# Attention and expert block on eight cores: expert products in turned form, a second output bank, and later query quads copied by ScalarE and multiplied by GpSimd

## Chip, cores and metric

The kernel runs on all 8 cores of one Trainium2 chip. Each core runs the same program on its own queries, and no core talks to another. The metric is the device time of the slowest core, in microseconds, as the median of several executions.

## What is computed

One transformer block in f32 on x of 2 x 1024 tokens with 128 features. Cut to what matters:

```
xn = layernorm(x)
q, k, v from xn: 16 heads of 64; k and v through a latent of 64 values per token
q = q * cos + rotate_half(q) * sin          # the same for k
scores = q k^T / 8, causal; probs = softmax(scores)
attn = (probs v) wo
combine = route(xn): sigmoid gate, 4 groups, best 2 groups, best 4 of 16 experts, weights * 2.5
moe = sum over e of combine[t, e] * (silu(xn up[e]) down[e]);  shared = silu(xn s_up) s_down
out = x + attn + moe + shared
```

## The kernel before

**Who does what.** Cores 0 to 3 take the first sequence and cores 4 to 7 the second; a core has every fourth token as its queries (NQ = 256) and all 1024 tokens as keys. Heads go in four quads of four heads (n = 0 to 3). Queries of a core are cut into 8 chunks of 32, paired short with long, (3,4), (2,5), (1,6), (0,7), so that each pair costs nine blocks of 128 keys. A step u (0 to 15) is one quad with one pair; quads 1 and 3 take the pairs in reverse. Within a step there are two rows r: r = 0 the short chunk, r = 1 the long one.

**A step's path.** TensorE makes the scores in PSUM banks 0 to 4 (`scores`, L416, products in L436). VectorE adds the mask, copies to SBUF and takes the row maximum (`row_max`, L789, L794). ScalarE takes the exponential and the sum (`softmax_exp`, L612, L615). VectorE turns 32x32 blocks (`turn_probs`, L799, L803). SyncE's queue moves the turned blocks to probT (`exchange`, L276, four transfers). Three steps later (LAG = 3) TensorE multiplies by the latents (`weigh`, L444, L459) into an output bank, ScalarE copies that to oT (`copy_output`, L618), TensorE multiplies by the head's mixed matrix into the other half of the same bank (`project`, L464, L469), and ScalarE scales by the reciprocal sums (`scale_rows`, L630). The last two helper calls all have the line of the helper `copy`, L555. GpSimd adds the scaled rows to acc (L1004) from step 4 on; at the end TensorE folds acc and the last two steps' scaled rows onto the expert sums in banks 6 and 7 (`fold_rows`, L522, L524), and VectorE adds x (L907).

**The output bank.** `out_bank(u)` (L117) is bank 5, but bank 0 for step 13 and bank 1 for step 14. `weigh(u)` may not begin before the bank is free, so it waits for the scaled rows of step u - 1 (L454), and for step 15 for those of step 12 (L452).

**The pieces of the next quad.** Quads 1, 2 and 3 are prepared in five pieces between the steps (`pieces_at`, L94; z = 0 queries, z = 1 to 4 keys), each in banks 6 and 7 (PIECE_BANK, two banks), so a piece may not be made before the one ahead has been read. Quad 1 begins at loop position k = -1, quad 2 at k = 2, quad 3 at k = 6. The queries' piece is `project_queries` (L318, L322): four products of 128x256. Then VectorE multiplies it by cosines and sines (`turn_queries`, L746, L753, one instruction of 1024 elements a partition, into prod), GpSimd subtracts the halves (`combine`, L921, L925, into qx), and SyncE's queue makes the swapped copy (`swap_queries`). The key pieces go the same way: `project_keys` (L327, L332), VectorE's `turn_piece` (L766, L777), GpSimd's `make_keys` (L936, L940). `project_piece` (L347) waits on VectorE's counter rope_dve for the piece ahead.

**The experts.** Up products and Silu stand early (L357, L580). Routing is spread over VectorE and GpSimd. At k = 9 and 10 TensorE spreads the weights (`spread`, L476) into banks 7 and 6, and VectorE multiplies them in (`gate`, L866, L869, two in each of the two positions). `expert_down` (L487, L494) then has 20 products of 128x128 in five parts of four at k = 11 to 15, with the hidden values as the fixed operand and the down matrix as the moving one, which sum directly into banks 6 and 7, tokens on the partitions.

**What sets the order.** Every engine has a program written out by hand, with semaphores between them; an engine takes its instructions strictly in that order. The loop positions k are the same on all engines. At a position k TensorE has: scores(k+1), project(k-4), fill(k,0), weigh(k-3), fill(k,1). VectorE has: row_max(k+1,0), fill(k,0), turn_probs(k), fill(k,1), row_max(k+1,1), reciprocals. ScalarE has: fill(k,0), exp(k+1,0), copy_output(k-3), fill(k,1), scale_rows(k-3), exp(k+1,1). A "fill" holds the pieces of the next quad, of the routing and of the experts. For the last positions the order of the waits in `weigh` reads:

```
elif u in (U - 3, U - 2):
    pe.wait_ge(max_done, 2 * (U - 1))
elif u == U - 1:
    pe.wait_ge(scaled_done, 2 * (U - 3))
else:
    pe.wait_ge(scaled_done, 2 * u)
```

Of the kernel before, what the change touches and what calls it, by code (L numbers as in the profile page):

```python
# [13 lines left out]
P = 128  # L14
# [72 lines left out]


def slot_of(n):

    return (0, -2, 4, 12)[n]
# [23 lines left out]


def out_bank(u):  # L117

    return {U - 3: 0, U - 2: 1}.get(u, OUT_BANK)


def block_kernel(nc, xq, xk, wq, wk, w_token, wv, wo, e_up, e_down,
                 c_rope_q, c_rope_k, c_ident, c_mask, c_sel, c_lower, c_fold, out):
    ctx = ExitStack()
    with ctx:
# [49 lines left out]
        top8 = sb("top8", [P, QT, 8])  # L175
        prefix = sb("prefix", [P, 2, QT, PAD + E])
        comb3 = sb("comb3", [P, QT, P], bf16)
        cT = sb("cT", [P, NQ], bf16)
# [20 lines left out]
        def chunk_pair(u):  # L199
# [18 lines left out]
        keys_pool, keys_dve = map(sem, "keys_pool keys_dve".split())  # L218
        in_q = [sem(f"in_q{s}") for s in range(2)]
        in_prob = [sem(f"in_prob{s}") for s in range(SLOTS)]  # L220
        scores_done, max_done, exp_done, rden_done, turn_done = map(
# [4 lines left out]
            sem, "comb_done combT_pe combT_act spread_pe gated".split())  # L226
        fold_pe, final_done, stored = map(sem, "fold_pe final_done stored".split())
        block = ctx.enter_context(nc.Block())
# [73 lines left out]
        def _(pe):  # L302
# [44 lines left out]
            def project_piece(n, z):  # L347
                pe.wait_ge(rope_dve, pieces_before(n, z))
                if z == 0:
                    project_queries(n)  # L350
                else:
                    project_keys(n, (z - 1) // 2, z % 2, PIECE_BANK, slice(0, KHALF))
# [91 lines left out]
            def weigh(u):  # L444
                s = u % SLOTS
                pe.wait_ge(in_prob[s], SWAP * (u // SLOTS + 1))
                if u == 0:
                    pe.wait_ge(mix_act, 4)
                elif u in (U - 3, U - 2):
                    pe.wait_ge(max_done, 2 * (U - 1))  # L450
                elif u == U - 1:
                    pe.wait_ge(scaled_done, 2 * (U - 3))  # L452
                else:
                    pe.wait_ge(scaled_done, 2 * u)  # L454
                for r in range(2):
                    c = STEPS[u][1][r]
                    for kb in range(c + 1):
                        half = slice(LAT * (kb % 2), LAT * (kb % 2) + LAT)
                        last = nc.tensor.matmul(ps[half, out_bank(u), r * P:(r + 1) * P],  # L459
                                                lat[:, TOKEN_BLOCKS.index(kb), :], probT[s][:, :, place(u, r, kb), :], start=(kb < 2), stop=(kb >= c - 1),  # L460
                                                tile_position=(0, LAT * (kb % 2)))
                last.then_inc(pv_done, 1)
# [24 lines left out]
            def expert_down(part):  # L487
                if part == 0:
                    pe.wait_ge(in_down, 16)
                    pe.wait_ge(gated, ECH // 2)  # L490
                products = [(i, c) for i in range(QT) for c in range(CH)]
                size = len(products) // 5
                for i, c in products[part * size:(part + 1) * size]:
                    nc.tensor.matmul(ps[:, 6 + i, 0:D], hid[:, c, i * P:(i + 1) * P], down[:, c, :],  # L494
                                     start=(c == 0), stop=False)

            def fill(u, slot):
# [9 lines left out]
                if (u, slot) == (SPREAD_AT - 1, 1):  # L507
                    pe.wait_ge(rope_dve, pieces_before(QUADS, 0))
                    pe.wait_ge(comb_done, 1)
# [5 lines left out]
                if slot == 0 and u in (SPREAD_AT, SPREAD_AT + 1):  # L515
                    spread(2 * (u - SPREAD_AT))
                    spread(2 * (u - SPREAD_AT) + 1)
                if slot == 1 and u >= U - 5:
                    expert_down(u - U + 5)
# [7 lines left out]
            for k in range(-1, U + LAG + 1):  # L527
                if k + 1 < U:
                    scores(k + 1)
                if U <= k < U + LAG - 1:  # L530
                    weigh(k - LAG)
                    project(k - LAG - 1)
                    continue
                if 0 <= k - LAG - 1 < U:
# [18 lines left out]
        def _(act):  # L553
# [76 lines left out]
            def scale_rows(u):  # L630
# [4 lines left out]
                for r in range(2):  # L635
                    to = scaled[u % 2][:, r, :] if u >= PER_QUAD else acc[:, STEPS[u][1][r], :]
                    col = 2 * u + r
                    copy(to, ps[:, out_bank(u), (2 + r) * D:(3 + r) * D], rden[:, col:col + 1]).then_inc(scaled_done, 1)

            def fill(u, slot):  # L640
                if (u, slot) in ((-1, 1), (0, 1)):
                    mixed(u + 1)
# [4 lines left out]
            for k in range(-1, U + LAG):  # L647
                fill(k, 0)
                if k + 1 < U:
                    softmax_exp(k + 1, 0)  # L650
# [16 lines left out]
        def _(dve):  # L667
# [77 lines left out]

            def turn_queries(n):  # L746
                dve.wait_ge(rope_pe, pieces_before(n, 1))
                if n:
                    dve.wait_ge(rot_done, n)
                else:  # L750
                    dve.wait_ge(in_rope_q, 16)
                halves = ps[:, PIECE_BANK:PIECE_BANK + 2, :].rearrange("p a (t n) -> p a t n", t=2)
# [14 lines left out]
            def turn_piece(n, z):  # L767
                if z == 0:
                    turn_queries(n)
                    return  # L770
# [113 lines left out]

            turn_queries(0)
            for z in range(1, FIRST_PIECES):
# [24 lines left out]
        def _(pool):  # L911
# [9 lines left out]
            def combine(n):  # L921
                pool.wait_ge(rope_dve, pieces_before(n, 1))
                if n >= 2:
# [12 lines left out]
            def make_keys(n, pair):  # L936
                pool.wait_ge(rope_dve, pieces_before(n, 2 * pair + 3))
                if n >= 2:
# [163 lines left out]
```

## Time and profile before

| | |
|---|---|
| runs of the kernel | 122.22, 122.86 and 130.76 us; median 122.86 us |
| the profiled execution | 121.35 us, of which 119.3 us are the span of its slowest core (core 3) |
| spans of the other cores | 116.7 to 118.1 us |
| busy: TensorE, VectorE | 100.1 us (84%), 83.0 us (70%) |
| busy: ScalarE, GpSimd | 54.1 us (45%), 39.2 us (33%) |

The span runs from the first to the last instruction of a core; 2.05 us of the profiled execution lie around it. Times in the rows are microseconds from the start of the span. An f32 product shows as two records of TensorE, so "x8" is four products. Records of TensorE overlap, since its products are pipelined: the chain of work gives the time that a group of them really takes.

### The profile page before, as it was taken

The page shows a single profiled execution, that of the slowest core. Times are in us where ns is not written, and L with a number is a line of the kernel's source. Part 1 is how long each engine was busy: PE and PEld are TensorE (multiplying, and loading weights), DVE is VectorE, ACT ScalarE, POOL GpSimd, SP SyncE. Part 2 cuts the span into 40 slices and gives each one's busy share as a digit, 9 for nine tenths or more (in the row PEclk, how much of TensorE's full clock was granted, in tenths as well). Part 3 has the DMA queues.
Part 4 walks back from the last instruction along what each step waited for, and adds up shares of the span by engine and source line. Part 5 has one row for each costly group of instructions (what it writes and reads, how often), then busy time and mean ns, then how long its engine had stood idle before and what let it go on. Part 6 is the DMA issues. An engine that isn't in the chain of part 4 may idle for free.

```text
span 119.3 us, 3490 instructions; the slowest of 8 cores (116.7 to 119.3 us)
## 1 busy us (share of the span) xinstructions
PE 100.1 (84%) x1386; PEld 62.1 (52%) x1386; DVE 83.0 (70%) x197; ACT 54.1 (45%) x142; POOL 39.2 (33%) x54
## 2 busy tenths in 40 slices
PE   6915998999998867799779999999977979769990
PEld 5704854667443242445447443664574756647760
DVE  0298707574699999999978999959678658740001
ACT  2216224336714522418277182763645661932640
POOL 6000126540307274093720537781121120220220
PEclk9998599999999999999999999999999999999999
DMA  1989999999300757638444572856652846658101
GB/s 48 227 103 344 334 188 295 275 200 350 123 11 0 173 140 177 141 83 228 108 130 104 118 179 63 211 125 145 155 135 74 200 84 156 162 116 233 47 5 44
DMA packets 13888, 17.99 MB, mean 151 GB/s; under 512 B 1968, under 2 KB 10800, under 8 KB 13872
## 3 DMA queue, kind: packets, MB, share of 16 engines
q1 hardware_dynamic: 13440, 17.40, 58.0%
q10 hardware_dynamic: 432, 0.37, 1.3%
q8 instruction: 11, 0.18, 0.6%
q14 instruction: 5, 0.04, 0.1%
HBM read 7.14 MB, written 0.13 MB: 61 GB/s over the span
## 4 chain that ended last, share of the span: by engine, by line
PE 50%; DVE 21%; ACT 10%; issue 9%; DMA 7%; SPq 1%; DVEq 0%; ACTq 0%
PE ps L459 10%; PE ps L436 8%; DMA wq_sb<-wq 7%; PE ps L332 7%; PE ps L469 7%; DVE turned L803 7%; PE ps L322 6%; DVE prod_k L777 6%; ACT prob L615 5%; PE ps L357 5%; PE ps L494 4%; ACT scaled L555 3%; DVE prod L753 3%; DVE prob L794 2%; PE ps L306 1%
## 5 line engine op out<-in xcount | busy, mean ns | idle before, releaser
L615 ACT ACTIVATE prob<-prob,negmax 128x512 f32<-128x512 f32 (+7 forms) x32 | 24.5, 769 | 17.0 <-DVE negmax L794 16.8
L803 DVE STREAM_TRANSPOSE turned<-prob 128x1152 f32<-128x1152 f32 x16 | 22.0, 1373 | 7.0 <-ACT prob L615 6.9
L459 PE MATMUL ps<-probT,lat 128*64 128x128 f32 x288 | 20.7, 278 | 5.4 <-ACT scaled L555 4.5
L794 DVE CUSTOM_DVE_ANT_0 prob<-ps,mask 128x512 f32<-128x512 f32 (+7 forms) x32 | 23.5, 740 | 2.3 <-PE ps L436 2.3
L459 PEld LDWEIGHTS ps<-probT,lat 128*64 128x64 f32 x288 | 17.0, 136 | 11.5 <-issue 11.3
L436 PE MATMUL ps<-kx,qx 64*32 64x384 f32 (+3 forms) x256 | 20.8, 435 | 0.7 <-ACT hid L580 0.5
L332 PE MATMUL ps<-latT,wk_sb 64*64 64x512 f32 (+1 forms) x160 | 17.6, 525 | 3.8 <-DVE prod L753 1.9
L940 POOL TENSOR_TENSOR kx<-prod_k 128x1024 f32<-128x1024 f32 x6 | 14.2, 2374 | 11.9 <-DVE prod_k L777 11.9
L436 PE MATMUL ps<-kx,qx_swap 64*32 64x256 f32 (+3 forms) x224 | 17.4, 413 | 0.0
L1004 POOL TENSOR_TENSOR acc<-acc,scaled 128x256 f32<-128x256 f32 x10 | 7.3, 729 | 28.1 <-ACT scaled L555 28.0
L777 DVE TENSOR_TENSOR prod_k<-ps,rope_k 128x1024 f32<-128x1024 f32 x12 | 14.7, 1223 | 0.9 <-PE ps L332 0.7
L436 PEld LDWEIGHTS ps<-kx,qx 64*32 64x32 f32 x256 | 7.7, 106 | 11.9 <-issue 10.5
L555 ACT ACTIVATE scaled<-ps,rden 128x128 f32<-128x128 f32 x24 | 7.4, 363 | 13.9 <-PE ps L469 12.4
L469 PE MATMUL ps<-mix,oT 128*32 128x128 f32 (+1 forms) x256 | 11.1, 279 | 0.9 <-ACT oT L555 0.9
L925 POOL TENSOR_TENSOR qx<-prod 128x512 f32<-128x512 f32 x4 | 5.1, 1271 | 20.6 <-DVE prod L753 20.6
L322 PE MATMUL ps<-xT,wq_sb 128*128 128x256 f32 x32 | 8.8, 421 | 1.5 <-DMA wq_sb<-wq 1.4
L763 DVE TENSOR_TENSOR prod_k<-ps,rope_k 128x512 f32<-128x512 f32 x8 | 5.2, 686 | 6.6 <-PE ps L332 6.6
L332 PEld LDWEIGHTS ps<-latT,wk_sb 64*64 64x64 f32 x160 | 4.5, 131 | 8.9 <-DVE prod_k L777 3.1
L469 PEld LDWEIGHTS ps<-mix,oT 128*32 128x32 f32 (+1 forms) x256 | 6.1, 108 | 5.5 <-issue 3.0
L555 ACT ACTIVATE oT<-ps 128x256 f32<-128x256 f32 (+2 forms) x20 | 6.2, 329 | 5.4 <-PE ps L459 5.3
L907 DVE TENSOR_TENSOR final<-xin,ps 128x256 f32<-128x256 f32 x1 | 0.4, 422 | 10.7 <-PE ps L524 10.7
L322 PEld LDWEIGHTS ps<-xT,wq_sb 128*128 128x128 f32 x32 | 6.1, 201 | 3.3 <-ACT xT L555 1.6
(103 smaller groups left out, 115.2 us busy)
## 6 DMA issues: line engine op xcount, KB each, us to landing
probT<-turned SPq DMA_DIRECT2D x64, 144.0 KB, 2.8
rope_k<-c_rope_k SPq DMA_DIRECT2D x4, 256.0 KB, 10.6
qx_swap<-qx SPq DMA_DIRECT2D x8, 128.0 KB, 2.9
up<-e_up SPq DMA_DIRECT2D x1, 640.0 KB, 10.4
down<-e_down SPq DMA_DIRECT2D x1, 640.0 KB, 13.5
wq_sb<-wq SPq DMA_DIRECT2D x2, 256.0 KB, 8.9
wk_sb<-wk SPq DMA_DIRECT2D x2, 256.0 KB, 10.4
wv_sb<-wv SPq DMA_DIRECT2D x2, 256.0 KB, 7.3
```

The lines of the kernel that those rows point to most:

```text
L322: last = nc.tensor.matmul(ps[:, PIECE_BANK + pair, t * NQ:(t + 1) * NQ], wq_sb[:, n, pair, t, :], xT[:, 0:NQ], start=True, stop=True)
L332: last = nc.tensor.matmul(ps[to:to + HD, bank + g, 0:tokens.stop - tokens.start], wk_sb[rows, 4 * n + 2 * pair + i, t, :], latT[rows, tokens],
L436: last = nc.tensor.matmul(places[CHUNK * h:CHUNK * (h + 1), at:at + width], (qx, qx_swap)[g][n % 2][row:row + HD, h // 2, c * CHUNK:(c + 1 ...
L459: last = nc.tensor.matmul(ps[half, out_bank(u), r * P:(r + 1) * P], lat[:, TOKEN_BLOCKS.index(kb), :], probT[s][:, :, place(u, r, kb), :], ...
L469: last = nc.tensor.matmul(ps[CHUNK * h:CHUNK * (h + 1), out_bank(u), (2 + r) * D:(3 + r) * D], oT[u % 2][rows, r, CHUNK * h:CHUNK * (h + 1 ...
L555: return nc.scalar.activation(dst, src, ACT.Copy, scale=scale)
L615: nc.scalar.activation(score_sb(u, r), score_sb(u, r), ACT.Exp, bias=negmax[:, col:col + 1], scale=-1.0, accum_out=den[:, col:col + 1]).th ...
L777: nc.vector.tensor_tensor(prod_k[pair][:, t].rearrange("p g (h n) -> p g h n", h=2), ps[:, PIECE_BANK:PIECE_BANK + 2, :].rearrange("p g (h ...
L794: nc.vector.tensor_tensor_reduce(score_sb(u, r), score_ps(u, r), score_mask(u, r), -HD ** -0.5, 3e38, ALU.add, ALU.min, accum_out=negmax[: ...
L803: nc.vector.transpose(turned[u % SLOTS][:].rearrange("p b i n -> p i b n"), prob[u % 2][:].rearrange("p (i b n) -> p i b n", i=BLOCKS, b=4 ...
L940: nc.gpsimd.tensor_tensor(kx[n % 2][:, pair], prod_k[pair][:, 0], prod_k[pair][:, 1], ALU.subtract).then_inc(keys_pool, 1)
L1004: nc.gpsimd.tensor_tensor(chunk_pair(u), chunk_pair(u), scaled[u % 2][:], ALU.add).then_inc(added, 1)
```

## The change

Three edits go together.

**Queries of quads 1 to 3.** VectorE's product of the queries (L753) is left to quad 0. For quads 1, 2 and 3 ScalarE copies the 1024 elements from banks 6 and 7 to prod (new `copy_queries(n)`, in fill(k,1)), and GpSimd multiplies prod by rope_q in place, waits for itself, and then subtracts as before. TensorE's first key piece of these quads (z = 1) waits for ScalarE's copy (q_copied) instead of VectorE's counter; the counts of rope_dve go down by the products left out (new `products_before`).

**A second output bank.** From step 8 (TWO_BANKS) to step 12 the even steps use bank 7 and the odd ones bank 5. `weigh(8)` now waits for all four gate products (gated), `weigh(9)` to `weigh(12)` for the scaled rows of two steps back instead of one, `weigh(15)` for those of step 11 instead of 12.

**Expert products turned.** Since bank 7 is taken, the 20 products of 128x128 become 10 products of 128x256 with the down matrix as the fixed operand, in five parts of two, which sum into bank 6 with features on the partitions. After the last part ScalarE copies the sum to downT (at k = 16), and two products with the identity (`turn_experts`, at k = 17) put it, turned, into banks 6 and 7.

```diff
 def out_bank(u):
-    return {U - 3: 0, U - 2: 1}.get(u, OUT_BANK)
+    if u in (U - 3, U - 2):
+        return u - (U - 3)
+    return 7 if TWO_BANKS <= u < U - 3 and u % 2 == 0 else OUT_BANK
...
             def project_piece(n, z):
-                pe.wait_ge(rope_dve, pieces_before(n, z))
+                if z == 1:
+                    pe.wait_ge(q_copied, n)
+                else:
+                    pe.wait_ge(rope_dve, products_before(n, z))
...
                 elif u == U - 1:
-                    pe.wait_ge(scaled_done, 2 * (U - 3))
+                    pe.wait_ge(scaled_done, 2 * (U - 4))
+                elif u == TWO_BANKS:
+                    pe.wait_ge(gated, ECH // 2)
+                elif u > TWO_BANKS:
+                    pe.wait_ge(scaled_done, 2 * (u - 1))
...
-                products = [(i, c) for i in range(QT) for c in range(CH)]
-                size = len(products) // 5
-                for i, c in products[part * size:(part + 1) * size]:
-                    nc.tensor.matmul(ps[:, 6 + i, 0:D], hid[:, c, i * P:(i + 1) * P], down[:, c, :],
-                                     start=(c == 0), stop=False)
+                for c in range(2 * part, 2 * part + 2):
+                    last = nc.tensor.matmul(ps[:, 6, 0:NQ], down[:, c, :], hid[:, c, :],
+                                            start=(c == 0), stop=(c == CH - 1))
+                if part == CH // 2 - 1:
+                    last.then_inc(down_pe, 1)
+
+            def turn_experts():
+
+                pe.wait_ge(down_act, 1)
+                pe.wait_ge(scaled_done, 2 * (U - 3))
+                for i in range(QT):
+                    nc.tensor.matmul(ps[:, 6 + i, 0:D], downT[:, i * P:(i + 1) * P], ident[:],
+                                     start=True, stop=False)
...
+            def copy_queries(n):
+
+                act.wait_ge(rope_pe, pieces_before(n, 1))
+                act.wait_ge(rot_done, n)
+                copy(prod[:].rearrange("p a t n -> p a (t n)"), ps[:, PIECE_BANK:PIECE_BANK + 2, :]).then_inc(q_copied, 1)
+
             def fill(u, slot):
+                for n in range(1, QUADS):
+                    if (2 * u, slot) == (slot_of(n), 1):
+                        copy_queries(n)
...
             def turn_piece(n, z):
                 if z == 0:
-                    turn_queries(n)
                     return
...
             def combine(n):
-                pool.wait_ge(rope_dve, pieces_before(n, 1))
+                if n == 0:
+                    pool.wait_ge(rope_dve, 1)
+                else:
+                    pool.wait_ge(q_copied, n)
+                    nc.gpsimd.tensor_tensor(prod[:], prod[:], rope_q[:].unsqueeze(1).broadcast_to([P, 2, 2, NQ]),
+                                            ALU.mult).then_inc(q_turned, 1)
+                    pool.wait_ge(q_turned, n)
```

VectorE at k = 2, where quad 2 begins: prod is the queries' product, turned the turned probabilities of step 2, prod_k the first key piece of quad 2. Before:

```order
L794 ISA prob,negmax<-ps,mask 128x128 [waits turn_done,scores_done]
L794 ISA negmax 128x1
L753 TENSOR_TENSOR prod<-ps,rope_q 128x1024 [waits rot_done,rope_pe]
L803 STREAM_TRANSPOSE turned<-prob 128x9x4x32 [waits exp_done]
L777 TENSOR_TENSOR prod_k<-ps,rope_k 128x1024 [waits keys_pool,rope_pe]
```

and with the change:

```order
L834 ISA prob,negmax<-ps,mask 128x128 [waits turn_done,scores_done]
L834 ISA negmax 128x1
L843 STREAM_TRANSPOSE turned<-prob 128x9x4x32 [waits exp_done]
L817 TENSOR_TENSOR prod_k<-ps,rope_k 128x1024 [waits keys_pool,rope_pe]
```

The queries' product is gone, and the transpose, which waits for ScalarE's exponentials, stands directly behind the row maximum.

ScalarE around the same place (k = 2), with the change; before, the same rows stand without the third:

```order
L647 ACTIVATE prob,den<-prob,negmax 128x896 [waits max_done]
L647 ACTIVATE prob,den<-prob,negmax 128x128 [waits max_done]
L587 ACTIVATE prod<-ps 128x1024 [waits rot_done,rope_pe]
L647 ACTIVATE prob,den<-prob,negmax 128x1024 [waits max_done]
L647 ACTIVATE prob,den<-prob,negmax 128x128 [waits max_done]
```

The copy of 1024 elements stands behind the exponentials of step 2's long row and step 3's short row, and TensorE's first key piece of quad 2 waits for it. At quad 3 (k = 6) copy_output(3), which waits for weigh(3), also stands ahead of it.

TensorE's last steps, from weigh(13) on (the rows with probT are weigh, those with oT are project). Before:

```order
L494 MATMUL ps<-down,hid 128x128 x4
L459 MATMUL ps<-probT,lat 64x128 [waits max_done,in_prob1]
L459 MATMUL ps<-probT,lat 64x128 x8
L469 MATMUL ps<-mix,oT 32x128 [waits o_copied]
L469 MATMUL ps<-mix,oT 32x128 x7
L459 MATMUL ps<-probT,lat 64x128 [waits max_done,in_prob2]
L459 MATMUL ps<-probT,lat 64x128 x8
L469 MATMUL ps<-mix,oT 32x128 [waits o_copied]
L469 MATMUL ps<-mix,oT 32x128 x7
L469 MATMUL ps<-mix,oT 32x128 [waits o_copied]
```

and with the change:

```order
L513 MATMUL ps<-hid,down 128x256 x2
L480 MATMUL ps<-probT,lat 64x128 [waits max_done,in_prob1]
L480 MATMUL ps<-probT,lat 64x128 x8
L490 MATMUL ps<-mix,oT 32x128 [waits o_copied]
L490 MATMUL ps<-mix,oT 32x128 x7
L480 MATMUL ps<-probT,lat 64x128 [waits max_done,in_prob2]
L480 MATMUL ps<-probT,lat 64x128 x8
L490 MATMUL ps<-mix,oT 32x128 [waits o_copied]
L490 MATMUL ps<-mix,oT 32x128 x7
L524 MATMUL ps<-ident,downT 128x128 [waits scaled_done,down_act]
L524 MATMUL ps<-ident,downT 128x128
L490 MATMUL ps<-mix,oT 32x128 [waits o_copied]
```

The last part of the expert products is half as many, twice as wide; the two products with the identity come in between project(13) and project(14).

## Rows read from the trace of the kernel before

**Rows 1.** The page: busy tenths of VectorE and granted TensorE clock, 40 slices.
```profile
DVE  0298707574699999999978999959678658740001
PEclk9998599999999999999999999999999999999999
```

**Rows 2.** Groups by form (busy us, mean ns | idle before): ScalarE's PSUM copies, GpSimd's subtraction.
```profile
L940 POOL TENSOR_TENSOR kx<-prod_k 128x1024 f32<-128x1024 f32 x6 | 14.2, 2374 | 11.9 <-DVE prod_k L777 11.9
...
L555 ACT ACTIVATE oT<-ps 128x256 f32<-128x256 f32 x12 | 4.5, 373 | 3.1 <-PE ps L459 3.1
...
L555 ACT ACTIVATE mix<-ps 128x512 f32<-128x512 f32 x4 | 2.2, 594 | 0.6 <-PE ps L382 0.4
```

**Rows 3.** Timeline (start us, us, engine) at k = -1, quad 1's queries and first keys.
```profile
30.81 0.19 ACT L615 ACTIVATION_READ_ACCUMULATOR prob<-prob,negmax 128x1 f32 x1
...
31.61 1.09 PE L332 MATMUL ps<-latT,wk_sb 64*64 64x512 f32 x8 [0.22 <-DVE prod L753]
```

**Rows 4.** Timeline at k = 2, quad 2's queries and first keys.
```profile
41.63 1.99 PE L322 MATMUL ps<-xT,wq_sb 128*128 128x256 f32 x8
...
43.89 1.04 ACT L615 ACTIVATE prob<-prob,negmax 128x896 f32<-128x896 f32 x1 [2.29 <-DVE negmax L794]
...
45.18 1.37 DVE L803 STREAM_TRANSPOSE turned<-prob 128x1152 f32<-128x1152 f32 x1
45.22 0.19 ACT L615 ACTIVATION_READ_ACCUMULATOR prob<-prob,negmax 128x1 f32 x1
...
45.32 1.09 PE L332 MATMUL ps<-latT,wk_sb 64*64 64x512 f32 x8 [1.69 <-DVE prod L753]
...
46.48 1.22 DVE L777 TENSOR_TENSOR prod_k<-ps,rope_k 128x1024 f32<-128x1024 f32 x1
```

**Rows 5.** Timelines at k = 6, quad 3's queries and first keys.
```profile
64.29 1.30 PE L459 MATMUL ps<-probT,lat 128*64 128x128 f32 x18
65.68 1.09 PE L332 MATMUL ps<-latT,wk_sb 64*64 64x512 f32 x8
...
66.84 1.22 DVE L777 TENSOR_TENSOR prod_k<-ps,rope_k 128x1024 f32<-128x1024 f32 x1
...
65.65 0.43 ACT L555 ACTIVATE oT<-ps 64x128 f32<-64x128 f32 x2 [0.74 <-PE ps L459]
```

**Rows 6.** Timelines: weigh(8) on TensorE; the last two gate products on VectorE.
```profile
87.09 1.28 PE L459 MATMUL ps<-probT,lat 128*64 128x128 f32 x18 [0.84 <-ACT scaled L555]
...
86.12 1.25 DVE L869 TENSOR_TENSOR hid<-hid,ps 128x512 f32<-128x512 f32 x2
```

**Rows 7.** Chain of work that ended last (start us, us), weigh(9) to weigh(10).
```profile
92.10 1.28 PE ps L459 x18
93.37 1.09 PE ps L494 x8
94.46 1.23 PE ps L436 x28
95.69 0.62 PE ps L469 x16
96.33 0.63 ACT scaled L555 x2
96.97 0.14 issue
97.10 1.28 PE ps L459 x18
```

**Rows 8.** The same chain, from the scaled rows of step 10 to weigh(15).
```profile
101.34 0.62 ACT scaled L555 x2
...
104.76 0.82 PE ps L469 x16
...
106.38 1.28 PE ps L459 x18
...
113.06 1.24 PE ps L459 x18
```

**Rows 9.** DMA issues: KB each, median us to landing.
```profile
probT<-turned SPq DMA_DIRECT2D x64, 144.0 KB, 2.8
```

**Rows 10.** TensorE's gap and slow stretch near the start: a window, then timeline rows.
```profile
12.00:13.00 1.00, 1.00 (x4) 0.68 (x3) 0.99 (x4) 0.00 (x0) 0.00 (x0) 0.50 1.05 386
...
8.54 0.41 PE L306 MATMUL ps<-ident,xn 128*128 128x128 f32 x2 [2.47 <-DVE xn L691]
10.31 2.79 PE L322 MATMUL ps<-xT,wq_sb 128*128 128x256 f32 x8 [1.36 <-DMA wq_sb<-wq]
```

More of the change, by code:

```diff
@@ L86, in pieces_before, with products_before @@
     return (FIRST_PIECES + (n - 1) * PIECES if n else 0) + z
+def products_before(n, z):
+    return pieces_before(n, z) - (n if z else max(n - 1, 0))
 def slot_of(n):
@@ L114 @@
 ROUTE_POOL = (1, 3, 5, 7, 8)
+TWO_BANKS = 8
 def out_bank(u):
-    return {U - 3: 0, U - 2: 1}.get(u, OUT_BANK)
+    if u in (U - 3, U - 2):
+        return u - (U - 3)
+    return 7 if TWO_BANKS <= u < U - 3 and u % 2 == 0 else OUT_BANK
 def block_kernel(nc, xq, xk, wq, wk, w_token, wv, wo, e_up, e_down,
@@ L176, in block_kernel @@
         prefix = sb("prefix", [P, 2, QT, PAD + E])
+        downT = sb("downT", [P, NQ])
         comb3 = sb("comb3", [P, QT, P], bf16)
@@ L219, in block_kernel @@
         in_q = [sem(f"in_q{s}") for s in range(2)]
+        q_copied, q_turned = sem("q_copied"), sem("q_turned")
         in_prob = [sem(f"in_prob{s}") for s in range(SLOTS)]
@@ L226, in block_kernel @@
             sem, "comb_done combT_pe combT_act spread_pe gated".split())
-        fold_pe, final_done, stored = map(sem, "fold_pe final_done stored".split())
+        down_pe, down_act, fold_pe, final_done, stored = map(
+            sem, "down_pe down_act fold_pe final_done stored".split())
         block = ctx.enter_context(nc.Block())
@@ L507, in fill @@
                 if (u, slot) == (SPREAD_AT - 1, 1):
-                    pe.wait_ge(rope_dve, pieces_before(QUADS, 0))
+                    pe.wait_ge(rope_dve, products_before(QUADS, 0))
                     pe.wait_ge(comb_done, 1)
@@ L517, in fill @@
                     spread(2 * (u - SPREAD_AT) + 1)
-                if slot == 1 and u >= U - 5:
+                if slot == 1 and U - 5 <= u < U:
                     expert_down(u - U + 5)
@@ L532, in _ @@
                     project(k - LAG - 1)
+                    if k == U + 1:
+                        turn_experts()
                     continue
@@ L648, in _ @@
                 fill(k, 0)
+                if k == U:
+                    act.wait_ge(down_pe, 1)
+                    copy(downT[:], ps[:, 6, 0:NQ]).then_inc(down_act, 1)
                 if k + 1 < U:
@@ L742, in _, with turn_queries @@
                 normalise(i)
[L746 to L751, printed above, removed]
+            def turn_queries():
+                dve.wait_ge(rope_pe, 1)
+                dve.wait_ge(in_rope_q, 16)
                 halves = ps[:, PIECE_BANK:PIECE_BANK + 2, :].rearrange("p a (t n) -> p a t n", t=2)
@@ L883, in fill @@
                     gate(2 * (u - SPREAD_AT) + 1)
-            turn_queries(0)
+            turn_queries()
             for z in range(1, FIRST_PIECES):
@@ L936, in make_keys @@
             def make_keys(n, pair):
-                pool.wait_ge(rope_dve, pieces_before(n, 2 * pair + 3))
+                pool.wait_ge(rope_dve, products_before(n, 2 * pair + 3))
                 if n >= 2:
```

## Prediction

> **What bounds the kernel now.** I read the page first. VectorE stands at nine tenths in nearly every slice from the eleventh to the thirtieth, and the clock of TensorE is full except in the fifth slice [rows 1]. So the middle, some 33 to 60 us, looks like VectorE's, and the chain of work says the same. Then I read the timelines at the three places where a quad's queries are made, since the change takes VectorE's product out there [rows 3 to 5]. The question at each is not how long that product is, but what the next instruction on each engine is waiting for. Last I read the chain from 87 us on [rows 6 to 8]. There one step takes 5.00 us (weigh(9) at 92.10, weigh(10) at 97.10): weigh 1.28, expert products 1.09, scores 1.23, project 0.62, all on TensorE, then 0.63 of ScalarE scaling the rows and 0.14 until weigh may begin. That last 0.77 (0.84 as the engine's own idle time [rows 6]) is the price of the single output bank.
>
> **The change part by part.**
>
> *VectorE's three products that go.* Each is some 1.2 us, like the key product [rows 4], so 3.7 us leave the engine. What do they leave on the path? At quad 2 the product stood between the row maximum and the transpose at 45.18. That transpose waits for the exponential begun at 43.89 and 1.04 long, and its accumulator read, so it could not start before about 45.06 [rows 4]: the gain is 0.1. And the key product behind it, at 46.48, waits for TensorE's keys (45.32 and 1.09 long). The product filled a hole. At quads 1 and 3 VectorE has to wait for TensorE's keys as well. I count 0 for all three; the far bound would be that all 3.7 came back.
>
> *ScalarE's copy of 1024 elements.* It is not in the trace. From the copies of 256 (373 ns) and 512 (594 ns) [rows 2] the slope is 221 ns for 256 elements, so 594 + 442 = 1036 ns. Bounds: 0.6 us (the copy of 512) below, 1.2 above (twice that). TensorE's first key piece cannot start before it ends, because the copy frees banks 6 and 7.
>
> - Quad 1: ScalarE is free about 0.1 after the start of its accumulator read, at 30.95 [rows 3]. The copy ends at 31.99, the keys start at 32.03 instead of 31.61: **+0.42**.
> - Quad 2: the copy stands behind the exponential whose read starts at 45.22. It runs from 45.32 to 46.36, the keys start at 46.40 instead of 45.32 [rows 4]: **+1.08**. Those keys are what VectorE's product at 46.48 was just reached by, and VectorE stays at nine tenths for the four slices after it [rows 1], so nothing absorbs this.
> - Quad 3: copy_output(3) stands ahead and needs weigh(3). It starts at 65.65 and has two copies in 0.43 [rows 5]. So the copy runs from about 65.98 to 67.02 and the keys start at 67.06 instead of 65.68: **+1.38**. Before, VectorE's product ran beside weigh(3) (64.29 to 65.6); the copy comes behind it. VectorE's key product moves from 66.84 to 68.2.
>
> Each delays TensorE, and through it the scores, the row maxima, and the exponentials of the next steps alike. Sum **+2.9**. With the bounds of the copy it is +1.6 to +3.4. The shifts add because between the three places I find no engine that waits for something unmoved.
>
> *GpSimd.* Its new product is the size of its subtraction of keys, 2.37 us [rows 2], so a quad's queries are ready about 1.1 + 2.4 us later than before. At quad 2 that is near 51 us, for scores(8) at 66.8; GpSimd was idle 11.9 us before its key subtractions alone [rows 2]. The SyncE queue's swap of the queries stands behind the exchange of the next step, and still meets finished queries. The routing pieces and key subtractions that queue behind it on GpSimd are late by at most 2 to 3 us, with a position or more in hand. I count 0; if the cover were gone, it would be the 2.4 once.
>
> *The second bank.* I walk TensorE's order from weigh(8), leaving the shift of +2.9 aside.
> - weigh(8) had started at 87.09; now it needs the gate products, which end at 86.12 + 1.25 = 87.37 [rows 6]: **+0.3**. These are set by VectorE's transpose ahead of them, which does not move. Its old wait is replaced, not removed.
> - weigh(9) and weigh(10) lose their waits of 0.84; three parts of expert products lose 0.09 each. The scaled rows of step 10 then start at 101.34 + 0.3 - 1.68 - 0.27 = 99.7 or 99.8: **-1.8** for this stretch, -1.5 with the first point.
> - From the scaled rows of step 10 (101.34) to project(11) (104.76) the chain is ScalarE's: the scaling, three exponentials, copy_output(11), 3.4 us in a row [rows 8]. TensorE has nothing else to do there but weigh(11) and the fourth expert part. So the wait of weigh(11), another 0.84, is gone and brings **nothing**. Project(11) starts at 103.25.
> - weigh(12) follows project(11) at once: **-0.84**. It had begun at 106.38, now at 104.1.
> - From there on TensorE is without a gap up to weigh(15) at 113.06 [rows 8]; its probabilities leave VectorE 1.3 to 1.5 earlier too, and the transfers take 2.8 us to land [rows 9], so weigh(14) still finds them, with about a microsecond to spare.
>
> *The turned experts.* Four products of 128x256 took 1.99 [rows 4], so two take 1.0 against 1.09 for four of 128x128 [rows 7]: -0.09 a part (-0.27 is in the line above, -0.1 for the last; the fourth is hidden). The two turns by the identity are new on TensorE between project(13) and project(14): two products of 128x128, half a part of 1.09, **+0.54**. ScalarE's copy of 256 elements, 0.37, falls while TensorE is at weigh(13), and covers itself; without that cover it costs 0.4.
>
> Tail: +0.3 - 1.8 - 0.84 - 0.1 + 0.54 = **-1.9**, of which I take -1.8. Bounds: 0 and -3.0 (rivals C and A).
>
> **Sum.** +2.9 - 1.8 = +1.1 us. On the profiled execution of 121.35 us that gives 122.45 us (span 120.4). That execution lies 1.5 below the median of 122.86. The two low runs, 122.22 and 122.86, have their middle at 122.5, and I put the changed kernel at 122.5 + 1.1 = **123.6 us**, +0.9%. A measurement of this kernel can tell about 2% from no change, some 2.4 us; +1.1 is within that.
>
> **The rivals.**
>
> *A. Tail gains all, and the copies hide* (ends faster). The four waits of weigh(9) to weigh(12) come back whole, -3.36, with -0.45 of expert parts, +0.54 and +0.3: -3.0. And VectorE, shorter by 3.7, pulls its row maxima and hence the exponentials ahead, so that the copies fall into idle ScalarE. For it: ScalarE is busy 45% only, and VectorE's nines [rows 1]. Against it: in rows 4 and 5 the copy is last in line whatever VectorE does. 122.5 - 3.0 = 119.5 us. It needs both to pass -2%.
>
> *B. TensorE's clock falls at quad 2* (ends slower). Before, the engine stood idle 1.69 us there [rows 4] at full clock. Now it would be idle from 43.6 to 46.4, 2.8 us. At the start of the trace it idled 2.47, worked 0.41, idled 1.36 and was then granted half its clock, 1.2 GHz, for one slice of 3 us [rows 1]; the eight records at 10.31 took 2.79 instead of 1.99 [rows 4, 10]. The price of such a stretch of full work is 1.5 us: +1.1 + 1.5 = +2.6, 125.1 us. It decides from the point where the gap at quad 2 is as harmful as those at 6 and 9 us; the rest of that stretch's fall hides behind VectorE. The Trainium skill, page "TensorE: Matmul & The Clock Gate", part 1, says that the clock is halved after idle time and returned after sustained work. By that rule the gap is a danger and rows 10 agree that such gaps cost it; by rows 4 alone the sum stands at +1.1.
>
> *C. The second bank gives nothing* (also slower). If the loop of scores, row maximum, exponential, transpose bounds the tail as soon as TensorE gets 0.8 ahead, the waits only change their name: scores(14) then waits for maxima. Tail 0 instead of -1.8, total +2.9, 125.4 us. For it: ScalarE and VectorE each stand behind the other in every step there. Against it: scores(15) asks for the maxima of step 13, which VectorE makes before ScalarE's scaling of step 9 at 96.33 [rows 7] is over, while scores(15) would start near 97.9. The Trainium skill, the same page, section "HAM oscillation — how this bites in real kernels", tells of a kernel in which PSUM double-buffering gave no further gain. By that the sum is +2.9; by rows 7, where ScalarE's scaling is 0.77 of every 5.00, it is +1.1.
>
> *D. The GpSimd path comes late*, so that scores(8) or scores(12) waits for the queries: +2.4 once, +3.5 in all. Some 15 us of slack speak against it.
>
> **How the numbers follow.** My forecast 0.56 (its own range 121.9 to 124.9), A 0.13, B 0.11, C 0.12, D 0.02, and 0.06 for mixtures on either side of it. Faster by over 2%: A, less the part of it that stays short of 2%, plus a little of the mixtures, 0.13. Slower: B, C and D, less the part of B and C that stays within 2%, plus the upper end of my own case, 0.22. Within 2%: 0.65. The range that should hold 8 in 10 reaches from 120.3 (half of A) to 126.2 (all of C, and B with a copy at its upper bound).
>
> **What would show it.** After, the timeline should show ScalarE copies of 128x1024 near 1.04 us; TensorE idle some 2.8 us ahead of quad 2's first keys and 1.4 ahead of quad 3's, with ScalarE as the releaser; VectorE idle about 1.1 to 2.8 us ahead of those key products; weigh(8) released by a gate product; no wait ahead of weigh(9) to weigh(12), but a new one ahead of project(11) of over a microsecond, on oT. VectorE's busy time should fall by 3.7 and its idle time rise by more. Weigh(8) should start about 3.2 later than before, weigh(15) about 1.1 later. I am wrong if quad 2's first keys start less than 0.5 later than before, if the steps after 87 us take under 4.1 us or over 4.7, or if the clock drops anywhere after the first 15 us.

## The result and the profile after

The changed kernel takes 125.56 us (median; 125.08 to 126.08) against 122.74 us (median; lowest 122.22). One execution of the kernel before, 130.76 us, fell in a slower state of the chip and does not enter the ratio. The ratio is 1.026, 95% interval 1.017 to 1.035: the change makes the kernel slower, but the interval leaves open whether by more than 2%. The forecast was 123.6 us.

The first thing to see is that a core's span consists of two parts. Up to the start of quad 1's query products on TensorE it takes 25 to 31 us, differing from core to core and run to run: in the changed kernel the very first query products begin at 8.25 to 11.11 us, and take 1.99 us on some cores and up to 3.78, at half the clock, on others. From quad 1's query products to the end all eight cores agree to 0.2 us. I call this the **stretch**, and it is the better measure: 90.9 to 91.1 us before, 94.2 to 94.4 after. So the change costs **+3.25 us** of the stretch, where the prediction had +1.1. (The medians of the whole time differ by 2.8, with the scatter of the start in them.)

The slowest core of the profiled execution is core 0, but the rows below are mostly of core 5, whose clock was full over the places shown (start us, us, engine, line; in brackets the idle time before and its releaser). First TensorE, changed kernel, core 5: the query products of quads 1, 2 and 3, each with the first keys behind it.

```profile
25.58 1.99 PE L336 MATMUL ps<-xT,wq_sb 128*128 128x256 f32 x8
...
29.25 1.09 PE L346 MATMUL ps<-latT,wk_sb 64*64 64x512 f32 x8 [0.58 <-ACT prod L587]
...
40.37 1.99 PE L336 MATMUL ps<-xT,wq_sb 128*128 128x256 f32 x8
45.10 1.09 PE L346 MATMUL ps<-latT,wk_sb 64*64 64x512 f32 x8 [2.74 <-ACT prod L587]
...
63.19 1.99 PE L336 MATMUL ps<-xT,wq_sb 128*128 128x256 f32 x8
65.11 1.30 PE L480 MATMUL ps<-probT,lat 128*64 128x128 f32 x18
67.87 1.09 PE L346 MATMUL ps<-latT,wk_sb 64*64 64x512 f32 x8 [1.45 <-ACT prod L587]
```

All three waits on ScalarE's copy are there. From the query products to the first keys it is 3.67, 4.73 and 4.68 us. At quad 2 it had been 3.69 [rows 4]; in the copy's own terms the delays are 0.36, 1.04 and 1.37.

But quad 2's products stand 14.79 us after quad 1's (13.34 before), and quad 3's 22.82 after quad 2's (20.73 before). That is +1.45 and +2.09, about 1.05 more each than the copy explains. The missing part is on VectorE, with GpSimd beside it (changed kernel, core 5; the rows at 43.79 and 46.26 show VectorE's waits at quad 2):

```profile
31.68 0.16 DVE L861 TENSOR_TENSOR route<-route 128x16 f32<-128x16 f32 x1
31.87 1.22 DVE L863 TENSOR_TENSOR route<-route 128x8 f32<-128x8 f32 x1
33.02 0.15 DVE L864 TENSOR_TENSOR route<-route 128x8 f32<-128x8 f32 x1
...
43.79 1.38 DVE L843 STREAM_TRANSPOSE turned<-prob 128x1152 f32<-128x1152 f32 x1 [0.93 <-ACT prob L647]
46.26 1.23 DVE L817 TENSOR_TENSOR prod_k<-ps,rope_k 128x1024 f32<-128x1024 f32 x1 [1.09 <-PE ps L346]
47.40 0.18 DVE L879 TENSOR_REDUCE route<-route 128x8 f32<-128x32 f32 x1
47.61 1.25 DVE L880 TENSOR_SCALAR route<-route 128x8 f32<-128x8 f32 x1
48.78 1.21 DVE L834 CUSTOM_DVE_ANT_0 prob<-ps,mask 128x1024 f32<-128x1024 f32 x1
...
31.80 1.27 POOL L971 TENSOR_TENSOR qx<-prod 128x512 f32<-128x512 f32 x1
...
47.57 1.27 POOL L971 TENSOR_TENSOR qx<-prod 128x512 f32<-128x512 f32 x1
```

Two instructions on eight elements a partition (L863 and L880) take 1.22 and 1.25 us. Each begins 0.04 to 0.07 after GpSimd's subtraction and ends 0.02 after it: that ends at 31.80 + 1.27 = 33.07 and 47.57 + 1.27 = 48.84, VectorE's at 33.09 and 48.86. Their neighbours take 0.15 to 0.18. In the kernel before the same two instructions are short (the first two rows below, core 3), but one other, at k = 4, is already long, beside a key subtraction that ends at 55.93 + 2.37 = 58.30:

```profile
34.19 0.17 DVE L823 TENSOR_TENSOR route<-route 128x8 f32<-128x8 f32 x1
...
47.83 0.17 DVE L840 TENSOR_SCALAR route<-route 128x8 f32<-128x8 f32 x1
...
57.30 1.05 DVE L850 TENSOR_TENSOR prefix<-route,top 128x32 f32<-128x32 f32 x1
...
55.93 2.37 POOL L940 TENSOR_TENSOR kx<-prod_k 128x1024 f32<-128x1024 f32 x1 [1.90 <-DVE prod_k L777]
```

In the tail, weigh(8) to weigh(12), changed kernel, core 5; these answer to [rows 6 to 8]:

```profile
89.71 1.28 PE L480 MATMUL ps<-probT,lat 128*64 128x128 f32 x18 [1.27 <-DVE hid L909]
90.92 1.13 PE L513 MATMUL ps<-hid,down 128*128 128x256 f32 x4
...
93.78 1.30 PE L480 MATMUL ps<-probT,lat 128*64 128x128 f32 x18
...
97.88 1.31 PE L480 MATMUL ps<-probT,lat 128*64 128x128 f32 x18
...
101.98 1.31 PE L480 MATMUL ps<-probT,lat 128*64 128x128 f32 x18
...
105.55 0.78 PE L490 MATMUL ps<-mix,oT 64*32 64x128 f32 x16 [1.20 <-ACT oT L587]
106.26 1.31 PE L480 MATMUL ps<-probT,lat 128*64 128x128 f32 x18
```

From weigh(8) to weigh(11) a step takes 4.07 to 4.10 us, against 5.00 before. Weigh(8) is released by the gate product. Where weigh(11) and weigh(12) would have gained more, TensorE waits 1.20 for copy_output(11), so that the step to weigh(12) takes 4.28. From quad 3's query products to the end it is 56.6 us against 56.9: the copy's +1.37 and the tail's -1.65.

### The profile page after: what moved, and what is told of

Same layout as the page of the kernel before. It is cut to its first block, busy times and chain, and to the rows that moved or that the text cites. A ratio compares the mean times of both kernels' runs of the same rounds, so it can differ in the third digit from the quotient of the medians.

```text
span 124.3 us, 3463 instructions; the slowest of 8 cores (119.5 to 124.3 us)
## 1 busy us (share of the span) xinstructions
PE 103.8 (84%) x1370; PEld 62.7 (50%) x1370; DVE 81.8 (66%) x194; ACT 57.1 (46%) x146; POOL 46.3 (37%) x57
## 4 chain that ended last, share of the span: by engine, by line
PE 43%; DVE 21%; ACT 13%; issue 12%; DMA 8%; SPq 1%; DVEq 0%; ACTq 0%
PE ps L480 8%; ACT prob L647 8%; PE ps L346 8%; DMA wq_sb<-wq 8%; PE ps L453 6%; PE ps L490 6%; DVE turned L843 5%; DVE prod_k L817 5%; PE ps L336 5%; PE ps L374 4%; DVE prob L834 4%; PE ps L513 3%; ACT prod L587 2%; DVE hid L909 1%; ACT scaled L587 1%
## 5 line engine op out<-in xcount | busy, mean ns | idle before, releaser
L346 PE MATMUL ps<-latT,wk_sb 64*64 64x512 f32 (+1 forms) x160 | 18.1, 540 | 7.1 <-ACT prod L587 4.8
L453 PE MATMUL ps<-kx,qx 64*32 64x384 f32 (+3 forms) x256 | 21.9, 454 | 0.7 <-ACT hid L612 0.5
L453 PE MATMUL ps<-kx,qx_swap 64*32 64x256 f32 (+3 forms) x224 | 18.3, 430 | 0.0
L966 POOL TENSOR_TENSOR prod<-prod,rope_q 128x1024 f32<-128x1024 f32 x3 | 7.1, 2371 | 15.7 <-ACT prod L587 15.7
L336 PE MATMUL ps<-xT,wq_sb 128*128 128x256 f32 x32 | 9.7, 457 | 2.7 <-DMA wq_sb<-wq 2.6
L336 PEld LDWEIGHTS ps<-xT,wq_sb 128*128 128x128 f32 x32 | 6.8, 225 | 4.8 <-issue 3.4
```

Source lines behind the costliest of these rows:

```text
L336: last = nc.tensor.matmul(ps[:, PIECE_BANK + pair, t * NQ:(t + 1) * NQ], wq_sb[:, n, pair, t, :], xT[:, 0:NQ], start=True, stop=True)
L346: last = nc.tensor.matmul(ps[to:to + HD, bank + g, 0:tokens.stop - tokens.start], wk_sb[rows, 4 * n + 2 * pair + i, t, :], latT[rows, tokens],
L453: last = nc.tensor.matmul(places[CHUNK * h:CHUNK * (h + 1), at:at + width], (qx, qx_swap)[g][n % 2][row:row + HD, h // 2, c * CHUNK:(c + 1 ...
```

## The experiments

All compare the stretch of every core, and its three parts: quad 1's to quad 2's query products, quad 2's to quad 3's, quad 3's to the end. They are read from the profiled execution of each kernel, on all eight cores; e3 to e6 were executed only that once.

**The two halves of the change alone.** e1_queries_only is the kernel before with the edits to the queries; e2_bank_only that with the second bank and the turned experts.

```diff
 # e2_bank_only, against the changed kernel
-                if z == 1:
-                    pe.wait_ge(q_copied, n)
-                else:
-                    pe.wait_ge(rope_dve, products_before(n, z))
+                pe.wait_ge(rope_dve, pieces_before(n, z))
...
-                for n in range(1, QUADS):
-                    if (2 * u, slot) == (slot_of(n), 1):
-                        copy_queries(n)
...
```

Expected of e1: 

> The kernel before with the edit of the queries alone; single output bank, experts as before. Measure: the stretch from the start of quad 1's query products on TensorE to the end of the span, 91.0 us on every core before, 94.2 with the whole change. Theory (three late first keys, 0.36 + 1.05 + 1.37, and two VectorE instructions of the routing held up by GpSimd, 1.05 each): 91.0 + 4.9 = 95.9. Rival (the second bank's tail costs part of it): 94.2 or less. Ratio by the theory 1.040.

Expected of e2: 

> The kernel before with the second output bank and the turned experts alone; queries multiplied by VectorE as before. Theory (tail -1.7): stretch 91.0 - 1.7 = 89.3, ratio 0.986. Rival (the tail's gain in the changed kernel exists only because ScalarE and VectorE are less loaded or the start is later): 90.5 to 91.5. No VectorE instruction of 128x8 over 0.3 us.

| | quad 1 to 2 | quad 2 to 3 | quad 3 to end | stretch | ratio (95%) |
|---|---|---|---|---|---|
| before | 13.34 | 20.73 | 56.9 | 91.0 | |
| changed | 14.79 | 22.82 | 56.6 | 94.25 | 1.026 (1.017 to 1.035) |
| e1, queries only | 14.79 | 22.81 | 58.25 | 95.85 | 1.036 (1.031 to 1.041) |
| e2, bank only | 13.34 | 20.73 | 55.35 | 89.4 | 0.989 (0.984 to 0.994) |

The halves add up: +4.85 and -1.6 are the +3.25 of the whole. The tail's gain needs nothing of the queries' edit, and the queries' edit brings nothing. The row of e2 is that of most cores. On cores 0 and 1 its stretch was 89.9 and 89.6; on core 0 weigh(14) waited 0.36 for the transfers of its probabilities, a wait that comes back in the last experiment.

**Holding GpSimd's subtraction back.** e3_held changes only when GpSimd subtracts.

```diff
                     pool.wait_ge(q_turned, n)
+                if n == 1:
+                    pool.wait_ge(max_done, 3)
+                if n == 2:
+                    pool.wait_ge(dve_routed, 2)
```

> The changed kernel, with GpSimd's subtraction of quad 1 held until row 0 of step 1 has its maximum, and that of quad 2 until VectorE's second routing stage is through. Theory (VectorE's 1.2 us instructions of 8 elements are blocked while GpSimd reads SBUF): both fall to 0.17 us, stretch 94.2 - 2.1 = 92.1. Rival (they are late for another reason, as their own semaphores or the clock): they stay at 1.2 and the stretch at 94.2 or above.

Quad 1 to 2 fell from 14.79 to 13.87 on all cores. That is 0.92 of the 1.05 expected, since the held subtraction pushes GpSimd's next one along, and that now runs into another routing instruction of VectorE, L873, which takes 0.32 instead of 0.18 (core 0):

```profile
34.50 2.38 POOL L990 TENSOR_TENSOR kx<-prod_k 128x1024 f32<-128x1024 f32 x1
...
36.61 0.32 DVE L873 TENSOR_TENSOR route<-route 128x32 f32<-128x32 f32 x1
```

Quad 2 to 3 fell from 22.82 to 21.78 on three cores, where the stretch was 92.3, but stayed at 22.7 to 22.8 on the other five, with 93.2 to 93.4. VectorE's instruction was short on all of them (0.17). Below it is shown on core 0, with the key product that follows the next row maxima, and then the clock of that core. A window's row has from, to and length, the busy times of TensorE, its weight loads, VectorE, ScalarE and GpSimd, then the granted clock, the DMA's busy share and GB/s:

```profile
46.82 0.17 DVE L880 TENSOR_SCALAR route<-route 128x8 f32<-128x8 f32 x1
...
49.22 1.23 DVE L817 TENSOR_TENSOR prod_k<-ps,rope_k 128x1024 f32<-128x1024 f32 x1 [0.77 <-PE ps L346]
...
44.00:46.00 2.00, 1.77 (x16) 0.43 (x24) 0.83 (x2) 0.18 (x1) 1.74 (x1) 0.77 0.57 142
46.00:48.00 2.00, 2.00 (x28) 0.73 (x16) 1.97 (x4) 0.00 (x0) 1.50 (x2) 0.50 0.93 215
```

So the first half of the theory held on every core, and the second only where the clock stayed full: it was 1.00 around quad 2 on the three cores that gained, and fell to 0.50 on each of the other five. On core 0 TensorE, at 1.2 GHz (0.50) in the second window, brought the keys late enough for VectorE to wait again, 0.77.

**Keeping TensorE busy in the gap.** e7_held_busy is e3 with five spare products ahead of quad 2's first keys.

```diff
                 for n, z in pieces_at(u, slot):
+                    if (n, z) == (2, 1):
+                        pe.wait_ge(mix_act, 4)
+                        for i in range(5):
+                            nc.tensor.matmul(ps[:, OUT_BANK, 0:NQ], wq_sb[:, 0, 0, 0, :], xT[:, 0:NQ],
+                                             start=True, stop=True)
                     project_piece(n, z)
```

> e3_held with five more products of 128x256 (spare, into the output bank that is free there) on TensorE while it waits for the copy of quad 2's queries. Theory (in e3 the cores that did not gain at quad 2 are those where the clock fell in the gap of 2.74 us, and the fall was covered in the changed kernel by GpSimd's hold on VectorE): the clock stays full around quad 2 on every core, quad 2's to quad 3's queries 21.8 on all eight, stretch 92.3 on all. Rival (the clock falls for another reason): some cores still show 22.7 to 22.8 and 93.3.

Quad 2 to 3 was 21.77 to 21.79 on all eight cores, the stretch 92.3 to 92.4, and the clock 1.00 from 44 to 56 us on each. So the gap of 2.74 us is what let the clock fall. In the kernels with a gap of 1.69 at this place (before, e2, e5, e6) it stayed at 1.00 on every core. Why it fell on five cores and not on the three others, with the same gap, stays open. In the changed kernel it fell too, on five of eight cores, of them core 0 (0.50 in this window), and cost nothing: core 0's stretch of 94.25 is that of core 1, whose mean clock was 1.000.

```profile
52.00:54.00 2.00, 2.00 (x24) 0.52 (x12) 1.97 (x3) 0.00 (x0) 1.51 (x2) 0.50 0.51 101
```

The reason is best seen on core 2, where the clock fell earliest:

```profile
46.89 1.23 DVE L817 TENSOR_TENSOR prod_k<-ps,rope_k 128x1024 f32<-128x1024 f32 x1 [1.98 <-PE ps L346]
48.03 0.17 DVE L879 TENSOR_REDUCE route<-route 128x8 f32<-128x32 f32 x1
48.24 0.35 DVE L880 TENSOR_SCALAR route<-route 128x8 f32<-128x8 f32 x1
...
47.29 1.28 POOL L971 TENSOR_TENSOR qx<-prod 128x512 f32<-128x512 f32 x1
```

TensorE's keys came 0.9 later than on core 5, and L880 took only 0.35 instead of 1.25, since GpSimd's subtraction ends at the same point whether VectorE comes early or late. Where the clock fell later, as on core 0, L880 was held in full, and TensorE's slower products fitted in that time. One loss covered the other. On the cores with a full clock the whole +1.04 is GpSimd's; on the others either loss alone is enough to make it. Core 2 shows one thing more: the reduction L879 ran in 0.17 us while the subtraction was under way, and the instruction behind it was held.

**Does GpSimd hold VectorE up by reading?** e5 and e6 put one instruction into the kernel before, beside VectorE's routing at k = -1; its result goes to a spare tile that nothing reads.

```diff
                         combine(n)
+                        if n == 1:
+                            pool.wait_ge(rope_dve, pieces_before(1, 2))
+                            nc.gpsimd.tensor_tensor(spare[:], rope_q[:], rope_q[:], ALU.add)   # e5
+                            nc.gpsimd.memset(spare2[:], 0.0)                                  # e6, in its place
```

> The kernel before with one more GpSimd instruction: rope_q + rope_q into a spare tile (128x512, reads SBUF, near 1.27 us), begun when quad 1's first key product is through, so beside VectorE's small routing instructions at k = -1. Theory (an instruction of VectorE with two SBUF inputs waits until a GpSimd instruction that reads SBUF is over): one 128x8 instruction takes near 1.2 us instead of 0.17, quad 1's to quad 2's queries 13.34 + 1.0 = 14.3, stretch 91.0 + 1.0 = 92.0. Rival (the delay in the changed kernel came from its other moves): 13.34 and 91.0.

> The same place, but the GpSimd instruction is a memset of a spare tile (128x1024, near 1.0 us), which reads nothing. Theory (it is the read side of SBUF that the two share): the 128x8 instructions stay at 0.17 us, 13.34 and 91.0. Rival (any busy GpSimd holds VectorE up): one of them takes near 1 us, 91.8.

e5, core 0, VectorE and GpSimd:

```profile
32.09 0.17 DVE L823 TENSOR_TENSOR route<-route 128x16 f32<-128x16 f32 x1
32.29 0.94 DVE L825 TENSOR_TENSOR route<-route 128x8 f32<-128x8 f32 x1
33.16 0.15 DVE L826 TENSOR_TENSOR route<-route 128x8 f32<-128x8 f32 x1
...
32.17 1.04 POOL L1025 TENSOR_TENSOR spare<-rope_q 128x512 f32<-128x512 f32 x1 [1.10 <-DVE prod_k L779]
```

e6, core 0:

```profile
32.05 0.17 DVE L825 TENSOR_TENSOR route<-route 128x8 f32<-128x8 f32 x1
...
31.91 0.95 POOL L1025 MEMSET spare<- 128x1024 f32 x1 [1.08 <-DVE prod_k L779]
```

With the reading instruction, quad 1 to 2 went to 14.11 on all cores (+0.77) and the stretch to 91.8. That is less than the 1.0 expected, since GpSimd's instruction took 1.04 and not 1.27. With the writing one, it was 13.34 and 91.0. One GpSimd instruction that reads SBUF is enough to make the delay at quad 1's place, and one of nearly the same length (0.95) that only writes does not.

**The copy ahead of copy_output(3).** e4 takes quad 3's copy one place forward on ScalarE.

```diff
-                    if (2 * u, slot) == (slot_of(n), 1):
+                    if n < 3 and (2 * u, slot) == (slot_of(n), 1):
                         copy_queries(n)
...
+                if 2 * k == slot_of(3):
+                    copy_queries(3)
                 if k >= LAG:
                     copy_output(k - LAG)
```

> The changed kernel, with ScalarE's copy of quad 3's queries ahead of copy_output(3). Theory (the copy waits for weigh(3) only by ScalarE's order): quad 3's first keys start about 0.1 after weigh(3) instead of 1.45, stretch 94.2 - 1.3 = 92.9. Rival (the delay passes to copy_output and project(3), or the copy is itself the price): above 93.6.

Quad 3's first keys waited 0.27 instead of 1.45, and quad 3 to the end fell from 56.6 to 55.5, the stretch to 93.1 (93.1 to 93.3). The keys start 3.50 us after the query products instead of 4.68. So 1.18 of quad 3's 1.37 was the place in the order, and 0.19 what is left of the copy's length.

**A version faster than both.** e8_best is e2 with three edits: the second bank goes to the odd steps from 9 on, copy_output(11) stands ahead of the exponentials, and GpSimd's key subtraction at k = 4 waits for VectorE's routing.

```diff
-TWO_BANKS = 8
+TWO_BANKS = 9
-    return 7 if TWO_BANKS <= u < U - 3 and u % 2 == 0 else OUT_BANK
+    return 7 if TWO_BANKS <= u < U - 3 and u % 2 else OUT_BANK
...
-                    pe.wait_ge(scaled_done, 2 * (U - 4))
+                    pe.wait_ge(scaled_done, 2 * (U - 3))
...
+                if k + 1 == U - 1:
+                    copy_output(k - LAG)
                 if k + 1 < U:
                     softmax_exp(k + 1, 0)
...
-                if k >= LAG:
+                if k >= LAG and k + 1 != U - 1:
...
             def make_keys(n, pair):
+                if (n, pair) == (2, 1):
+                    pool.wait_ge(dve_routed, 3)
```

> e2_bank_only with three more edits: the second bank goes to the odd steps 9 and 11, so that weigh(8) does not wait for the gate products (-0.4); copy_output(11) ahead of the exponentials of step 15 on ScalarE, so that project(11) comes 1.2 earlier (-0.8 to -1.2, unless the transfers of step 14 or 15 are then late); GpSimd's keys of quad 2, pair 1, held until VectorE's routing of k = 4 is through, so that the instruction that takes 1.05 us there takes 0.17 (-0.85). Theory: quad 2's to quad 3's queries 20.73 - 0.85 = 19.9, quad 3's queries to the end 55.35 - 1.2 to - 1.6, stretch 91.0 - 1.55 - 2.2 = 87.2, ratio 0.970. Rival (each only hands the wait on): 89.4.

It takes 120.2 us, ratio to the kernel before 0.979 (0.973 to 0.985): faster, though the interval again leaves open whether by 2%. The stretch is 87.6 to 88.5, where 87.2 was expected. Quad 2 to 3 is 19.88, as expected: VectorE's instruction of 1.05 us went to 0.19. Quad 3 to the end is 54.4 to 55.3, where 53.75 to 54.15 was expected. The rest went into a new wait (core 2, VectorE, then TensorE):

```profile
54.90 0.19 DVE L878 TENSOR_TENSOR prefix<-route,top 128x32 f32<-128x32 f32 x1
...
104.57 1.31 PE L471 MATMUL ps<-probT,lat 128*64 128x128 f32 x18 [1.15 <-DMA probT<-turned]
```

Weigh(14) now waits 1.15 for the transfers of step 14, and 0.75 to 1.61 on the other cores. The two tail edits weren't run apart, so how the gain divides between them stays open.

## Why the prediction was off, point by point

The measured 125.56 us lies inside the stated range of 120.3 to 126.2, near its upper end, and outside the 121.9 to 124.9 of the forecast's own case. It also lies next to the 125.1 of rival B and the 125.4 of rival C, and that is chance: the clock cost the changed kernel nothing, and the second bank did gain.

- **VectorE's products go and bring nothing: right.** At quad 2 the transpose waited 0.93 for ScalarE's exponential and the key product 1.09 for TensorE. VectorE's busy time fell from 83.0 to 81.8 us only, where 3.7 less was forecast, mostly since the two blocked instructions count as busy.
- **The copy: right in mechanism and size.** +0.42, +1.08 and +1.38 were forecast, 0.36, 1.04 and 1.37 measured. The copy takes 1.00 us (1.036 from the slope). e1 shows the same delays without the second bank, and e4 that quad 3's is mostly its place in ScalarE's order.
- **"GpSimd ... I count 0": this step failed.** I asked only whether GpSimd's results would be in time, and they are: rival D did not occur. I did not ask what its new 2.37 us does to its neighbour. It pushes the subtraction to where VectorE's routing runs, and that holds up a short VectorE instruction on the critical path: +1.05 at quad 1 and +1.04 at quad 2. These are the missing 2.1 us. Moving the subtraction away gave back 1.9 of them on every core once the clock was kept full (e3, e7), and the hold of 0.14 on L873 is most of the rest; e5 makes the same delay without the change. A row of 1.05 us for 32 elements (L850) stood in the trace of before. The Trainium skill, "SBUF — State Buffer", section "Who interferes with whom", says that a VectorE instruction with two SBUF inputs contends with a GpSimd instruction that reads SBUF, not with one that only writes, and the one that comes second is blocked entirely. By that rule the price of an overlap is what is left of the GpSimd instruction. The traces agree for L863, L850 and e5's L825, which each have two inputs and end 0.02 to 0.05 after GpSimd's instruction, and e6 agrees on the writing one. L880 is a tensor_scalar with one input; the same section of the Trainium skill says that tensor_scalar can enter VectorE's two-port modes, and can then contend with GpSimd. That L880 is held is shown (1.25 beside the subtraction, 0.17 in e3), but no run here shows by which mode.
- **The tail, -1.8: near.** -1.6 measured (e2; -1.65 in the changed kernel against e1). Weigh(8) lost 0.43 instead of 0.3, project(11) had the wait on ScalarE that was foreseen, 1.20, and the two turns took 0.64 instead of 0.54.
- **Rival B, the clock: half right.** It fell behind the gap foreseen, on five of eight cores, yet the stretch didn't grow, because VectorE was held up at that moment anyway. In e3, with the hold gone, it cost 0.9 to 1.0, not the 1.5 put down for it.
- **Rival C, no gain from the bank: refuted by e2.** Rival A fell on both counts: the copies don't hide (e1), and the tail alone gave 1.6 of its 3.0 (e2).
- **The signs.** Two of the three that were to show the prediction wrong appeared: the clock dropped after the first 15 us, and steps behind weigh(8) took 4.07 to 4.10, at or under the bound of 4.1. Counted from quad 1's query products, weigh(8) starts 5.3 later than before and weigh(15) 3.3 later, where 3.2 and 1.1 were forecast: both are 2.1 to 2.2 more, so the missing part was there before the tail began.

The two missing terms of 1.05 each are the error; without them the change would have cost about +1.2, close to the forecast +1.1.

## What to carry to other kernels

When work moves to GpSimd, look not only at whether it is in time but at which VectorE instructions now fall beside it: the short ones on the critical path. Here instructions with two SBUF inputs, and one tensor_scalar with one, each cost all that was left of a long GpSimd instruction, up to 1.1 us. Moving the GpSimd instruction can push it, or the one behind it, beside another. An instruction whose duration is several times that of its neighbours of the same size is the sign, and it may stand in the trace before any change. And an engine's instruction that fills the time in which it would wait anyway is free where it stands; moved to an engine with something ahead of it, it sets the end.

## What the runs showed of the hardware

After a TensorE gap of 2.74 us ahead of quad 2's first keys the granted clock fell to 0.50 on five of eight cores in e3, and on none in e7, where the gap was filled down to 0.58. Beside a GpSimd subtraction that reads SBUF, VectorE's two-input instructions on 8 and 32 elements (L863, L850) and a tensor_scalar on 8 (L880) were held to its end, while a reduction (L879, 0.17) was not; beside a GpSimd memset of 0.95 us a two-input instruction took its usual 0.17. In e5 GpSimd's sum of a tile with itself took 1.04 us, the subtraction of two parts of the same size 1.27. The cores' start to quad 1's products varied from 25.3 to 30.8 us within and between runs, more than the change itself, while the stretch behind it repeated to 0.2 us before and with the change, and only to 0.6 and 0.9 in e2 and e8, where weigh(14) waited for transfers on some or all cores.
